# Eight head pairs written out one after another, without the padding at either end, in an attention and feed-forward block

## The chip, the core and the metric

One core of a Trainium2 chip runs the kernel. The metric is the time of one execution on the device in microseconds (us). A profile is one further execution, recorded by the hardware: TensorE appears as PE (its weight loads as PEld), VectorE as DVE, ScalarE as ACT, GpSimd as POOL and SyncE as SP; a small q behind an engine's name means its sequencer.

## What is computed

A layer on 2048 tokens of 256 numbers, in float32: a latent attention with 16 heads, then a feed-forward block with weights stored as whole numbers, each with a layer norm before and behind it and a residual.

```python
# x: (1, 2048, 256)
q = (ln(x) @ wq.T).reshape(B, S, 16, 192)            # 128 without, 64 with rotation (rope)
kv_lat, k_pe = split(ln(x) @ wkv_a.T, [64, 64])
q_lat = einsum('bshd,hdc->bshc', q_nope, wkv_b_h[:, :128])
kv_cache = rmsnorm(kv_lat, kv_norm_w)                # one latent of 64 for all heads
scores = (q_lat . kv_cache + rope(q_pe) . rope(k_pe)) * 192 ** -0.5   # causal
out_lat = einsum('bsht,btc->bshc', softmax(scores), kv_cache)
out = einsum('bshc,hdc->bshd', out_lat, wkv_b_h[:, 128:])
x = x + ln(out.reshape(B, S, 2048) @ wo.T)
x = x + ln(down(silu(gate(ln(x))) * up(ln(x))))      # 704 hidden units
```

## The kernel before

**Stages.** A setup (about 70 us) normalises the tokens in four groups of 512, turns them, and makes the latent keys and values, which stay on the chip. Then the attention goes through eight pairs of heads (`PAIRS`), some 900 us. The last 200 us are the output projection (`attend`), the layer norms and the feed-forward block, in four chunks of 512 tokens.

**One pair.** A pair has 8 units (`UNITS`); unit j holds the query tiles j and 15 - j, which together need 17 key blocks a head. Each unit has six steps, three a head, so a pair has 48 steps (`STEPS`). A step k goes down a line of engines: PE scores (`score`, L724 to L729, three products for one in full precision), DVE maximum (`maxima`, L1296), ACT exponential (`exponentials`, L1036), ACT rounds to float16 (`high_probs`, shown as L985, the line of the helper `copy`), DVE the rest (`low_probs`, L1303), an SP transpose by DMA of both halves into `probT` (`turn`, L326), and four steps later (`LAG`) PE sums the values (`add_values`, L750 to L752). Score banks rotate over three places.

**Side work.** `plan_attention` lists what else happens at step k: `project` (the queries of the unit two ahead, 12 products), `turn_query`, `absorb` (the next pair's weights, k = 35), `turn_wo`, `value_map` (k = 45, two products at L823, once a pair) and `turn_out`. The SP queue also fetches the next pair's key weights behind the steps 0 to 3 and this pair's value weights behind the steps 4 to 7.

**The loop.** PE, ACT, DVE and POOL run the pairs in a loop on the chip of four rounds with two pairs in the text (`Fori(0, PAIRS // 2)`: L782, L1067, L1318, L518); SP's queue has all eight pairs written out. Because the text is the same in each round, every pair does the same things:

- In the first pair the steps behind by `LAG`, the output of the unit before and the one before that have no real input. So DVE fills `prob16` with ones at the start (L1186), SP turns six pieces of it into `probT` (L313 to L315), POOL clears `norm_out` and `below`, PE adds up those values and turns those outputs, and later real data take their places.
- In the last pair a ninth is prepared: `absorb` at k = 35, `project` for its units 0 and 1 at k = 40 and 46, `turn_query` at k = 44, and its first two score steps at k = 46 and 47, with their maxima and one exponential. SP fetches the last pair's key weights once more.
- Waits in the loop compare a semaphore with a number worked out in a register.

**Behind the loop.** ACT waits for the ropes of all units, the two of the ninth pair with them, before it rounds the first outputs, as the new tiles lie where the old ones lay:

```python
            act.wait_ge(s["roped"], PAIRS * UNITS + 2)          # L1133
            for q in range(PAIRS):
                high_out(q, out_T[:, q, 0:512], max(q - 2, 1))
```

DVE then takes the remainders (`o_lo`, L1468), PE multiplies (`attend`, L844), and between its steps turns the feed-forward weights (`turn_gate_up`, L921), which SP starts to load behind the same waits (L340 to L345, first load L365) and DVE makes floats (`to_float`, L1350).

Of the kernel before, what the change touches and what calls it, by code (L numbers as in the profile page):

```python
# [18 lines left out]
P = 128  # L19
# [10 lines left out]
D = 256  # L30
KT = D // P
# [62 lines left out]
def build(nc, x, wq, wkv_a, wkv_b, wo, kv_norm_w, wq_gate, s_gate, wq_up, s_up, wq_down, s_down,  # L94
# [3 lines left out]
    LAST = PAIRS * UNITS - 1  # L98
    assert STEPS % SCORE_SLOTS == STEPS % PROB_SLOTS == STEPS % TURN_SEMS == 0

    def turned_in(p, k):

        return 16 * (p * (STEPS // TURN_SEMS) + k // TURN_SEMS + 2)
# [7 lines left out]
    with ctx:  # L111
# [127 lines left out]
        with ExitStack() as passing:  # L239
# [22 lines left out]
            gmap_ok projected qn_ok roped q_turned q_hi_ok q_lo_ok scored slots_full  # L262
# [11 lines left out]
        def _(sp):  # L274
# [37 lines left out]
            sp.wait_ge(s["slots_full"], 1)  # L312
            for k in range(-TURN_SEMS, 0):  # L313
                a, w = 2 * steps[k]["at"], 2 * steps[k]["nb"]
                sp.dma_start_transpose(probT[:, a:a + w, :], split_of(k, 2)).then_inc(s[f"turned{k % TURN_SEMS}"], 16)  # L315
            sp.wait_ge(s["pad_ok"], 1)

            def turn(p, k):

                a, w = 2 * steps[k]["at"], 2 * steps[k]["nb"]  # L320
                sp.wait_ge(s["split_lo"], p * STEPS + k + 3)

                last = max(steps[k]["users"])
                if p * STEPS + last >= -LAG:
                    sp.wait_ge(s["valued"], p * STEPS + last + LAG + 2)
# [12 lines left out]


            sp.wait_ge(s["exped"], PAIRS * STEPS + 1)  # L340
            sp.wait_ge(s["maxed"], PAIRS * STEPS + 2)
            sp.wait_ge(s["q_lo_ok"], PAIRS * UNITS + 1)
            sp.wait_ge(s["roped"], PAIRS * UNITS + 2)
            sp.wait_ge(s["gmap_ok"], PAIRS)
            sp.wait_ge(s["w_split"], PAIRS + 1)  # L345
# [46 lines left out]
        def _(pool):  # L392
# [77 lines left out]
            def weigh(r, u, link):  # L470
                pool.wait_ge(s["weight_ok"], u + 2)
                pool.wait_ge(s["raw_ok"], u + 2)
# [4 lines left out]
            def scale(r, u, link):  # L477
                pool.wait_ge(s["inverse_ok"], u + 2)
# [10 lines left out]
            LEAD = 1 + 2  # L489
            PER = 8 + 1 + 1 + 8 * 4  # L490
            count = [0]

            def first_link(ins):
# [7 lines left out]
            first_link(None)  # L501
# [1059 lines left out]
```

## Time and profile before

| | |
|---|---|
| median of three runs | 1167.48 us (1167.05 to 1169.2) |
| the profiled execution | 1169.36 us, its span 1167.6 us |
| PE busy | 1046.6 us, 90% of the span |
| DVE busy | 899.2 us, 77% |
| ACT busy | 791.4 us, 68% |
| POOL busy | 568.6 us, 49% |
| the DMA queue of SP | 160.92 MB, 80.3% of 16 engines |

The profile is read as a time line: the program's line number, the engine, what it writes and reads, and in brackets how long the engine sat idle before it and what ended that. A matmul's length in such a row overlaps the next one's; the chain's rows give the distance from start to start.

### The profile page before, as it was taken

What the parts mean: (1) busy time and instruction counts of PE and PEld (TensorE: products, weight loads), DVE (VectorE), ACT (ScalarE), POOL (GpSimd) and SP (SyncE); (2) the same over time, 40 slices, a digit from 0 to 9 for tenths busy, and PEclk for the clock granted to TensorE, in tenths of its full rate; (3) what the DMA queues carried; (4) which work ended last, traced back from release to release, by engine and by line L of the source; (5) the groups of instructions that cost most, each with busy time, mean ns of one, the idle gap of its engine ahead of it and who ended that gap; (6) DMA issues with size and microseconds to landing.
All of it is one profiled execution on the core that took longest, in us unless ns stands there. A gap on an engine that the chain in (4) does not pass through costs nothing.

```text
span 1167.6 us, 30622 instructions
## 1 busy us (share of the span) xinstructions
PE 1046.6 (90%) x11217; PEld 865.9 (74%) x11217; DVE 899.2 (77%) x1418; ACT 791.4 (68%) x1230; POOL 568.6 (49%) x996
## 2 busy tenths in 40 slices
PE   3678998999899989988999899889998997799996
PEld 2566887888678867867787788768876886677875
DVE  6667988788688877867888798778886985676674
ACT  1257887787678877867788788778886884433331
POOL 3443555455345544644464455445653552455532
PEclk9889999999999999999999999999999998999998
DMA  7039999999899989997999999999999997001100
GB/s 175 12 72 171 178 165 152 190 180 161 141 182 180 162 161 168 175 148 146 175 177 161 165 180 180 141 168 178 177 158 162 173 168 169 19 1 36 36 10 28
DMA packets 603816, 162.93 MB, mean 140 GB/s; under 512 B 590096, under 2 KB 603408, under 8 KB 603664
## 3 DMA queue, kind: packets, MB, share of 16 engines
q1 hardware_dynamic: 603664, 160.92, 80.3%
q8 instruction: 93, 1.52, 0.5%
q14 instruction: 59, 0.48, 0.1%
HBM read 13.93 MB, written 2.10 MB: 14 GB/s over the span
## 4 chain that ended last, share of the span: by engine, by line
PE 55%; DVE 16%; DMA 13%; issue 10%; POOL 3%; ACT 2%; SPq 1%; ACTq 0%; POOLq 0%; DVEq 0%
DMA probT<-prob 13%; PE scores L724 8%; PE scores L728 8%; PE scores L729 7%; DVE prob L1303 5%; PE latent L750 4%; DVE negmax L1296 4%; PE latent L752 3%; PE latent L751 3%; PE scores L638 3%; PE shared L638 2%; PE shared L639 2%; PE shared L640 2%; PE scores L639 2%; PE scores L640 2%
## 5 line engine op out<-in xcount | busy, mean ns | idle before, releaser
L1296 DVE TENSOR_REDUCE negmax<-scores 128x1 f32<-128x640 f32 (+7 forms) x386 | 349.1, 905 | 166.4 <-PE scores L729 164.4
L1303 DVE TENSOR_TENSOR prob<-prob 128x640 f16<-128x640 f32 (+7 forms) x384 | 363.1, 946 | 0.0
L1036 ACT ACTIVATE prob<-scores,negmax 128x640 f32<-128x640 f32 (+7 forms) x385 | 331.0, 860 | 7.3 <-DVE negmax L1296 5.8
L985 ACT ACTIVATE prob<-prob 128x640 f16<-128x640 f32 (+7 forms) x384 | 309.2, 805 | 15.8 <-issue 4.2
L724 PE MATMUL scores<-kT_hi,q_hi 128*128 128x512 f32 (+2 forms) x691 | 281.5, 407 | 18.2 <-issue 8.4
L750 PE MATMUL latent<-v_hi,probT 128*128 128x65 f16 x2197 | 247.5, 197 | 45.6 <-DMA probT<-prob 45.3
L750 PEld LDWEIGHTS latent<-v_hi,probT 128*128 128x128 f16 x2197 | 199.7, 97 | 100.4 <-DMA probT<-prob 62.1
L728 PE MATMUL scores<-kT_lo,q_hi 128*128 128x512 f32 (+2 forms) x691 | 270.0, 391 | 0.0
L729 PE MATMUL scores<-kT_hi,q_lo 128*128 128x512 f32 (+2 forms) x691 | 247.5, 358 | 0.0
L751 PE MATMUL latent<-v_lo,probT 128*128 128x64 f16 x2197 | 243.9, 193 | 0.0
L752 PE MATMUL latent<-v_hi,probT 128*128 128x65 f16 x2197 | 242.6, 193 | 0.0
L752 PEld LDWEIGHTS latent<-v_hi,probT 128*128 128x128 f16 x2197 | 206.2, 97 | 0.0
L751 PEld LDWEIGHTS latent<-v_lo,probT 128*128 128x128 f16 x2197 | 205.9, 100 | 0.0
L473 POOL TENSOR_TENSOR wsum<-weight,raw_out 128x4 f32<-128x4 f32 x65 | 32.7, 503 | 323.7 <-ACT weight L1052 323.7
L724 PEld LDWEIGHTS scores<-kT_hi,q_hi 128*128 128x128 f32 x691 | 132.2, 191 | 35.3 <-issue 15.0
L729 PEld LDWEIGHTS scores<-kT_hi,q_lo 128*128 128x128 f32 x691 | 132.6, 192 | 15.1
L728 PEld LDWEIGHTS scores<-kT_lo,q_hi 128*128 128x128 f32 x691 | 136.2, 197 | 6.1
L638 PE MATMUL shared<-w_hi,xT_hi 128*128 128x256 f32 x264 | 75.6, 287 | 1.4 <-DVE q_lo L1289 1.4
L479 POOL TENSOR_TENSOR norm_out<-raw_out,inverse 128x128 f32<-128x128 f32 x65 | 26.2, 403 | 103.5 <-DVE inverse L1310 103.5
L639 PE MATMUL shared<-w_lo,xT_hi 128*128 128x256 f32 x264 | 75.3, 285 | 0.0
L640 PE MATMUL shared<-w_hi,xT_lo 128*128 128x256 f32 x264 | 75.0, 284 | 0.0
L985 ACT ACTIVATE qn<-shared 128x512 f32<-128x512 f32 x66 | 39.4, 598 | 50.3 <-PE shared L640 50.0
(193 smaller groups left out, 1887.6 us busy)
## 6 DMA issues: line engine op xcount, KB each, us to landing
probT<-prob SPq DMA_TRANSPOSE x390, 4.3
wqn<-L_attn_wq SPq DMA_DIRECT2D x9, 256.0 KB, 3.5
out_T<-L_attn_x SPq DMA_DIRECT2D x4, 512.0 KB, 4.1
wo_sb<-L_attn_wo SPq DMA_DIRECT2D x16, 128.0 KB, 3.0
x_res<-L_attn_x SPq DMA_DIRECT2D x4, 512.0 KB, 3.5
out<-result SPq DMA_DIRECT2D x8, 256.0 KB, 2.1
wqr<-L_attn_wq SPq DMA_DIRECT2D x18, 64.0 KB, 3.0
w_int<-L_ffn_wq_down SPq DMA_DIRECT2D x2, 352.0 KB, 3.7
```

The source lines that it names most:

```text
L638: pe.matmul(dst, w_h, x_h, start=start, stop=False)
L639: pe.matmul(dst, w_h, x_l, start=False, stop=False)
L724: pe.matmul(dst, qh, kh, start=True, stop=False)
L728: pe.matmul(dst, qh, kl, start=False, stop=False)
L729: return pe.matmul(dst, ql, kh, start=False, stop=True)
L750: pe.matmul(latent[:, c0:c0 + C + 1], probT[:, hi + n], v_hi[:, b, :], start=n == 0, stop=False)
L751: pe.matmul(latent[:, c0:c0 + C], probT[:, hi + n], v_lo[:, b, :], start=False, stop=False)
L752: m = pe.matmul(latent[:, c0:c0 + C + 1], probT[:, lo + n], v_hi[:, b, :], start=False, stop=n == nb - 1)
L985: return act.activation(dst, src, ACT.Copy, **kw)
L1036: act.activation(prob[:, k % PROB_SLOTS, 0:w], scores[:, k % SCORE_SLOTS, 0:w], ACT.Exp, bias=negmax[:, r, part:part + 1]).then_inc(s["exp ...
L1296: dve.tensor_reduce(negmax[:, st["unit"] % 2, st["part"]:st["part"] + 1], scores[:, k % SCORE_SLOTS, 0:st["nb"] * P], AX.X, ALU.max, negat ...
L1303: dve.tensor_tensor(split_of(k, 1), prob[:, k % PROB_SLOTS, 0:w], split_of(k, 0), ALU.subtract)\
```

## The change

PE, ACT, DVE and POOL get the eight pairs written out, and each pair's steps are left out where they have no real input or no reader. Two helpers, `sides` and `finishes`, say which side work stands. The numbers in the waits lose the extra counts.

```diff
+    def sides(p, k):
+        return [(what, j) for what, j in side[k]
+                if (p < PAIRS - 1 or what != "absorb" and (what not in ("project", "turn_query") or j < UNITS))
+                and (p > 0 or j >= 0)]
+    def finishes(p, k):
+        return [(what, j) for what, j in finish[k] if p > 0 or j >= 0]
...
-            sp.wait_ge(s["slots_full"], 1)
-            for k in range(-TURN_SEMS, 0):
-                a, w = 2 * steps[k]["at"], 2 * steps[k]["nb"]
-                sp.dma_start_transpose(probT[:, a:a + w, :], split_of(k, 2)).then_inc(s[f"turned{k % TURN_SEMS}"], 16)
...
-                    if k < 4:
+                    if k < 4 and p < PAIRS - 1:
                         sp.wait_ge(s["absorbed"], p + 1)
-                        load_key_weights(min(p + 1, PAIRS - 1), k)
-                    elif k < 8:
+                        load_key_weights(p + 1, k)
+                    elif 4 <= k < 8:
...
-            sp.wait_ge(s["roped"], PAIRS * UNITS + 2)
+            sp.wait_ge(s["roped"], PAIRS * UNITS)
...
-            pool.memset(norm_out[:, :, :, :, :], 0.0).then_inc(s["norm_ok"], 1)
-            pool.memset(below[:, :, :, :], 0.0).then_inc(s["below_ok"], 1)
...
-            with pe.Fori(0, PAIRS // 2) as two:
-                for p in (two * 2, two * 2 + 1):
-                    reader = [("qn_ok", p * UNITS + 2)]
+            reader = [("qn_ok", 2)]
+            for p in range(PAIRS):
+                for k in range(STEPS):
+                    nk = (k + 2) % STEPS
+                    if p * STEPS + k + 2 < PAIRS * STEPS:
...
+                        score(nk)
+                    before = [what for what, j in sides(p, k)] == ["project"]
+                    if not before and p * STEPS + k >= LAG:
+                        add_values(p, k - LAG)
...
-            act.wait_ge(s["roped"], PAIRS * UNITS + 2)
+            act.wait_ge(s["roped"], PAIRS * UNITS)
...
-            for name in ("ffn_ok", "h_ok", "result_free", "split_lo", "split_lo"):
+            for name in ("ffn_ok", "h_ok", "result_free"):
                 dve.sem_inc(s[name], 1)
-            dve.memset(prob16[:, :], 1.0).then_inc(s["slots_full"], 1)
...
-            with dve.Fori(0, PAIRS // 2) as two:
-                for p in (two * 2, two * 2 + 1):
-                    for k in range(STEPS):
+            for p in range(PAIRS):
+                for k in range(STEPS):
+                    if p * STEPS + k + 2 < PAIRS * STEPS:
```

Where the instructions move, on three engines (`out<-in` by the program's names). PE's rows at the end of the loop's text before: the last value sums, then the branch that goes back to the score of step 2 of the next pair, and behind it the output projection.

```order
L750 MATMUL latent<-v_hi,probT 128x65
L751 MATMUL latent<-v_lo,probT 128x64
L752 MATMUL latent<-v_hi,probT 128x65
L782 REGISTER_ALU
L782 COMPARE_AND_BRANCH
L638 MATMUL scores<-o_hi,gmap_hi 128x512
L639 MATMUL scores<-o_lo,gmap_hi 128x512
```

PE's rows at the same place after, between the second pair and the third.

```order
L735 MATMUL latent<-v_hi,probT 128x65
L733 MATMUL latent<-v_hi,probT 128x65
L734 MATMUL latent<-v_lo,probT 128x64
L735 MATMUL latent<-v_hi,probT 128x65
L707 MATMUL scores<-kT_hi,q_hi 128x512
L711 MATMUL scores<-kT_lo,q_hi 128x512
L712 MATMUL scores<-kT_hi,q_lo 128x512
L707 MATMUL scores<-kT_hi,q_hi 128x512
```

The register row and the branch are gone there, and the score follows the value sums directly.

DVE's first rows before, at the start of the program: `prob` is the ring `prob16`, `stats` the statistics of the first tokens.

```order
L1181 UNCONDITIONAL_BRANCH
L1186 MEMSET prob 128x8704
L1207 BN_STATS stats<-out_T 128x6 x4
L1209 MEMSET pause 128x1
L1211 BN_AGGR meanvar<-stats 128x2 x4
L1213 TENSOR_SCALAR vareps<-meanvar 128x4
```

And after.

```order
L1166 UNCONDITIONAL_BRANCH
L1191 BN_STATS stats<-out_T 128x6 x4
L1193 MEMSET pause 128x1
L1195 BN_AGGR meanvar<-stats 128x2 x4
L1197 TENSOR_SCALAR vareps<-meanvar 128x4
```

The fill of 8704 columns no longer stands ahead of the first statistics; the rest has kept its order.

ACT's rows at the end of the attention before: `qn` takes the queries of the ninth pair's second unit, the last exponential (1024 wide) is that pair's step 0, and `o_hi` is the first work of the output projection.

```order
L985 ACTIVATE prob<-prob 128x1024
L1032 REGISTER_ALU
L1036 ACTIVATE prob<-scores,negmax 128x512
L1020 REGISTER_ALU
L985 ACTIVATE qn<-shared 128x512
L985 ACTIVATE prob<-prob 128x512
L1032 REGISTER_ALU
L1036 ACTIVATE prob<-scores,negmax 128x1024
L1067 REGISTER_ALU
L1067 COMPARE_AND_BRANCH
L985 ACTIVATE o_hi<-out_T 128x512 x5
```

And after, from the rounding of step 46 on, as before.

```order
L968 ACTIVATE prob<-prob 128x1024
L1019 ACTIVATE prob<-scores,negmax 128x512
L968 ACTIVATE prob<-prob 128x512
L968 ACTIVATE o_hi<-out_T 128x512 x5
L968 ACTIVATE wg_hi<-scores 128x2x256
```

One copy, one exponential, the registers and the branch have left; `o_hi` follows the rounding of step 47.

## Rows read from the trace of the kernel before

**Rows 1.** Busy time in a stretch: its us, PE, PEld, DVE, ACT, POOL, clock, DMA share, GB/s.

```profile
902.00:965.00 63.00, 62.59 (x790) 53.09 (x789) 55.66 (x80) 52.99 (x82) 35.95 (x67) 1.00 1.05 170
```

**Rows 2.** Waits, 855 to 902 us (last pair's start): total, times, longest.

```profile
PE latent L750 <- DMA probT<-prob: 7.1, 4, 2.6
```

**Rows 3.** Time line of PE: start, us, line; the value map of each pair.

```profile
175.06 0.70 PE L823 MATMUL shared<-wo_T,wvb 128*128 128x256 f32 x2 [0.16 <-DVE q_lo L1289]
285.06 0.70 PE L823 MATMUL shared<-wo_T,wvb 128*128 128x256 f32 x2 [0.19 <-DVE q_lo L1289]
399.22 0.48 PE L823 MATMUL shared<-wo_T,wvb 128*128 128x256 f32 x1 [0.18 <-DVE q_lo L1289]
511.65 0.48 PE L823 MATMUL shared<-wo_T,wvb 128*128 128x256 f32 x1 [0.16 <-DVE q_lo L1289]
628.35 0.70 PE L823 MATMUL shared<-wo_T,wvb 128*128 128x256 f32 x2 [0.16 <-DVE q_lo L1289]
738.49 0.48 PE L823 MATMUL shared<-wo_T,wvb 128*128 128x256 f32 x1 [0.16 <-DVE q_lo L1289]
852.75 0.70 PE L823 MATMUL shared<-wo_T,wvb 128*128 128x256 f32 x2 [0.16 <-DVE q_lo L1289]
965.49 0.48 PE L823 MATMUL shared<-wo_T,wvb 128*128 128x256 f32 x1 [0.17 <-DVE q_lo L1289]
```

**Rows 4.** Time line of PE where the loop's second round begins.

```profile
294.46 0.79 PE L724 MATMUL scores<-kT_hi,q_hi 128*128 128x512 f32 x1 [3.70 <-issue]
```

**Rows 5.** Time line of DVE at the start of the program.

```profile
3.10 7.31 DVE L1186 MEMSET prob<- 128x8704 f16 x1 [3.10 <-issue]
...
13.50 0.73 DVE L1219 TENSOR_SCALAR prob<-out_T,meanvar,rstd 128x256 f32<-128x256 f32 x2 [0.75 <-POOL rstd L414]
```

**Rows 6.** SP's issue of the first tokens and of the norm weights.

```profile
1.22 0.42 SPq L276 DMA_DIRECT2D out_T<-L_attn_x  x1
4.61 1.11 SPq L302 DMA_DIRECT2D wcol<-L_attn_kv_norm_w  x2
```

**Rows 7.** Those transfers: KB each, us from issue to landing.

```profile
out_T<-L_attn_x SPq DMA_DIRECT2D x1, 512.0 KB, 4.4
...
wcol<-L_attn_kv_norm_w SPq DMA_DIRECT2D x2, 0.2 KB, 3.7
```

**Rows 8.** The chain of waits: start, us, what; first value sums and later side work.

```profile
72.47 0.03 PE latent L751
...
953.72 0.12 PE shared L639
...
963.55 0.48 PE shared L704 x4
```

**Rows 9.** Time line of PE in the absorb of the last pair.

```profile
943.47 0.64 PE L687 MATMUL shared<-wkb,wqn 128*128 128x64 f32 x4
```

**Rows 10.** Time lines at the attention's end, of ACT, DVE, PE and SP.

```profile
969.45 0.60 ACT L985 ACTIVATE qn<-shared 128x512 f32<-128x512 f32 x1 [0.79 <-PE shared L640]
...
970.69 0.87 DVE L1303 TENSOR_TENSOR prob<-prob 128x512 f16<-128x512 f32 x1
...
975.77 2.19 ACT L985 ACTIVATE o_hi<-out_T 128x512 fp32r<-128x512 f32 x4 [4.21 <-POOL qn L426]
...
978.85 0.42 DVE L1350 TENSOR_SCALAR w_flt<-w_int 128x512 f32<-128x512 int32 x1
...
977.27 0.77 PE L638 MATMUL scores<-o_hi,gmap_hi 128*128 128x512 f32 x1 [6.08 <-DVE o_lo L1468]
...
981.98 0.63 PE L921 MATMUL scores<-ident,w_flt 128*128 128x128 f32 x4
...
970.43 3.73 SPq L326 DMA_TRANSPOSE probT<-prob  x2
975.95 2.79 SPq L365 DMA_DIRECT2D w_int<-L_ffn_wq_gate  x6
```

**Rows 11.** DMA queues of the page: packets, MB, share.

```profile
q8 instruction: 93, 1.52, 0.5%
```

More of the change, by code:

```diff
@@ L320, in turn @@
                 a, w = 2 * steps[k]["at"], 2 * steps[k]["nb"]
[L321 to L325, printed above, removed]
+                sp.wait_ge(s["split_lo"], p * STEPS + k + 1)
+                last = p * STEPS + max(steps[k]["users"])
+                if last >= 0:
+                    sp.wait_ge(s["valued"], last + 1)
                 sp.dma_start_transpose(probT[:, a:a + w, :], split_of(k, 2)).then_inc(s[f"turned{k % TURN_SEMS}"], 16)
@@ L741, in add_values @@
                 st = steps[k]
-                if k >= 0 and k % 6 == 0:
-                    pe.wait_ge(s["raw_ok"], p * UNITS + st["unit"] + 1)
+                if k % 6 == 0 and p * UNITS + st["unit"] > 0:
+                    pe.wait_ge(s["raw_ok"], p * UNITS + st["unit"])
                 pe.wait_ge(s[f"turned{k % TURN_SEMS}"], turned_in(p, k))
@@ L788, in _ @@
                         if nk % 6 == 0:
                             pe.wait_ge(s["q_lo_ok"], p * UNITS + steps[nk]["unit"] + 1 + UNITS * (k + 2 == STEPS))
-                        pe.wait_ge(s["exped"], p * STEPS + max(k, 1))
+                        if p * STEPS + k > 0:
+                            pe.wait_ge(s["exped"], p * STEPS + k)
                         score(nk)
-                        before = [what for what, j in side[k]] == ["project"]
-                        if not before:
-                            add_values(p, k - LAG)
@@ L834, in _ @@
+                    if before and p * STEPS + k >= LAG:
+                        add_values(p, k - LAG)
             wide0, wide1 = scores[:, 0], scores[:, 1]
@@ L943, in _ @@
             attend(0, between_first)
-            pe.wait_ge(s["qn_ok"], PAIRS * UNITS + 2)
+            for name, value in reader:
+                pe.wait_ge(s[name], value)
             turn_out(LAST - 1, 0, 0)
@@ L1066, in _ @@
             high_keys(3)
[L1067 to L1070 removed]
+            for p in range(PAIRS):
+                for k in range(STEPS):
+                    high_probs(p, k)
+                    if p * STEPS + k + 1 < PAIRS * STEPS:
                         exponentials((k + 1) % STEPS, p * STEPS + k + 1)
[L1072 to L1090 removed]
@@ new lines, in _ @@
+                    for what, j in finishes(p, k):
+                        if what == "weigh":
+                            take_sums(p * UNITS + j, j % 2)
+                    for what, j in sides(p, k):
+                        if what == "project":
+                            take_queries(j % 2, p * UNITS + j + 1)
+                        elif what == "turn_query":
+                            high_queries(j % 4, p * UNITS + j + 1)
+                        elif what == "turn_wo":
+                            act.wait_ge(s["wo_turned"], p + 1)
+                            copy(wo_T[:, :, :].rearrange("p h n -> p (h n)"), shared[:, :]).then_inc(s["wo_T_ok"], 1)
+                        elif what == "value_map":
+                            act.wait_ge(s["gmapped"], p + 2)
+                            copy(g_f[:, :], shared[:, 0:D], scale=wcol[:, 0:1]).then_inc(s["gmap_sb"], 1)
+                        elif what == "turn_out":
+                            pair = p if j >= 0 else (p + PAIRS - 1) % PAIRS
+                            take_turned(pair, p * UNITS + j, j % UNITS)
```

245 lines of the change are left out of this document (102 added, 143 removed).

## The prediction

> **What bounds the kernel now.** I began with the busy times of long stretches. In the quiet part of the last pair PE is busy for 62.59 of 63.00 us, against 55.66 for DVE and 52.99 for ACT [rows 1]. There PE is the bound: work taken from PE shortens the time about one for one, up to what DVE and ACT have to spare (7 and 10 us in the 63). Next I asked the waits what PE waits for at the start of a pair: the transposes, 7.1 us in four waits in the last pair [rows 2]. So a pair has two regimes, one in which transposes come late and one in which PE is full. The other waits I looked up where the change touches them: at the start of the program, where the loop turns, and behind the attention.
>
> **The loop's turn.** The time line shows what a turn does: PE's first score of the third pair has 3.70 us of idle time ahead of it that nothing in the profile ended [rows 4]. What of this is lost for good I read from a mark once a pair, the value map. Its eight starts are 110.00, 114.16, 112.43, 116.70, 110.14, 114.26 and 112.74 us apart [rows 3]. The second, fourth and sixth hold a turn: mean 115.04. The other four hold none: mean 111.33. The change makes all alike, so each of three turns gives 3.71 us, together 11.1 us. This holds in one number the idle time, a slower clock behind it if there is one, and what is won back later. The bounds are far apart, since the pairs without a turn differ among themselves by 2.7 us: from 114.16 - 112.74 = 1.4 us a turn (4.3) to 116.70 - 110.00 = 6.7 (20).
>
> **The start.** DVE fills the ring from 3.10 to 10.41 us before it touches the tokens [rows 5]. These were issued at 1.22 and landed 4.4 us later, at 5.6 [rows 6, 7]. Without the fill the statistics start at about 5.65 instead of 10.41, 4.8 us earlier. Ahead of the first normalisation (13.50, [rows 5]) DVE also waits for the norm weights: the second of these two issues begins at about 5.1 and lands 3.7 us later, at 8.8 [rows 6, 7]; with the 0.2 us of work behind it this gives 9.1 and a gain of 4.4. All later setup hangs on this line, and the next tokens land long before they are asked for. Term: 4.4, bounds 3.1 (transfers 1.3 us later) and 4.8. The six transposes of filling run beside the setup and nobody waits for them: nothing.
>
> **The first pair.** PE loses four steps of padded values: 21 blocks of three products at 0.03 us [rows 8], 2.0 us, and two small turns. DVE's maxima and remainders are back to back there, so PE is not what ends first. I take 0.3, bounds 0 and 2.0.
>
> **The last pair.** SP no longer fetches 448 KB of key weights at its start. Their DMA time is 0.459 MB at 170 GB/s [rows 1], 2.7 us, in just the regime in which PE waits 7.1 us for transposes [rows 2]. Only the waits behind the loads can shrink: I take 1.5, between nothing and 2.7. The Trainium skill (DMA: Bandwidth & Descriptors, Latency and other measured facts) states an effective 261 GB/s for DMA transposes. By that the engines would have room beside the 170 GB/s seen here, the loads would cost 1.8 us of them, and the sum would be some 0.5 us smaller; the trace shows the engines' share at 1.05 at 170 GB/s [rows 1], so the measured rate decides.
>
> In the full regime PE loses the absorb at k = 35, 1.2 us (the row's four products take up to 0.64, [rows 9]; there are eight and two turns), the project at k = 40, twelve products at 0.12 [rows 8], 1.4 us, and the turn of queries at k = 44, 0.48 [rows 8]. DVE and ACT lose a piece with the first and the last of these, and their 7 to 10 us to spare in 63 [rows 1] are 2.5 or more in the 22 us concerned, so they follow. Term: 3.0, bounds 1.0 (a third, if PE's gaps just open) and 3.2.
>
> In the last two steps stand a project (1.4), two scores, two maxima and an exponential for the ninth pair. Step 47's rounding on ACT waits behind the copy of that project's queries, which takes 0.60 and came 0.79 late. Without both, DVE's last remainder, now from 970.69 to 971.56, ends 1.4 us earlier [rows 10].
>
> **Behind the attention.** ACT sits idle for 4.21 us until POOL has roped the ninth pair's queries, though nobody reads them, and PE for 6.08 us [rows 10]. After the change ACT goes straight on. After the change ACT goes straight on, and PE follows 1.5 us later (975.77 to 977.27, [rows 10]). What ends last then is not this line but the feed-forward weights: SP loads them from 975.95, and the two transposes ahead in its queue end at 974.16. DVE has the first ones as floats at 979.27, 3.3 us behind the loads' start, while PE turned them only at 981.98, because it came late [rows 10]. After the change, with the clock of before: loads from 974.2, floats at 977.5, and PE, waiting, turns them then. 981.98 - 977.5 is 4.5, beside the 1.4 above. Bounds of the two together: 3.0 (only the loads' start) and 7.5 (all of PE's idle time and the last steps). Next late are these loads.
>
> **Sum.** 11.1 + 4.4 + 0.3 + 1.5 + 3.0 + 1.4 + 4.5 = 26.2 us. The profiled execution took 1169.36, 1.8 more than its span and 1.9 more than the median, so the median after should be 1167.5 - 26.2 = 1141.3 us; a profiled execution, 1143.
>
> **Rivals.** *The turns are mostly won back.* If the transposes at a pair's start are what counts, a turn is worth 1.4 and the sum is 19.4: 1148 us. For it: the pair with the shortest turn loses only that against the slowest without. Against: the order is the same for all three turns. Chance 0.12.
>
> *Registers cost more than I say.* Every step has a register sum ahead of a wait; if some lay bare, pairs without a turn would shorten too. At 0.02 us a step, 384 steps, it is 8 us more: 1133 us. Against: 62.59 of 63.00 leaves PE nothing to win [rows 1]; ACT and DVE do their sums while they work. Chance 0.09.
>
> *Start and end give less.* Tokens or weights land later, and each gives half: 5 us less, 1146. Chance 0.08.
>
> *The long text stalls (slower).* A turn costs 3.7 us of waiting, presumably for instructions. If a straight text of some ten thousand products stalled likewise, seven stalls on the path (26.2 / 3.7) would eat the gain, and with one at each of the 93 blocks fetched [rows 11] the kernel would take about 1485 us. Against: these 93 blocks of 16 KB are all of PE's instructions, so before, too, each was fetched when executed, most of them in straight text, and in 63 us of that PE lost 0.4 [rows 1]. Chance 0.02. The Trainium skill (Runtime: NRT & Kernel Launch, Instruction fetch mechanics) says that a taken branch breaks the sequential prefetch, while crossing from block to block is mostly hidden; by that this rival is void, and the trace of before agrees on both counts.
>
> *It does nothing.* If each term came at its lower bound the sum would be 4.3 + 3.1 + 0 + 0 + 1.0 + 3.0 = 11.4: 1156 us. No case inside a measurement's error (0.2%, 2.3 us) follows from rows; 0.02 is left for it.
>
> **Numbers.** The main case has 0.67. Range 1131 to 1150: it takes in the first three rivals, leaves out the stall and all lower bounds at once, and has room above the sum for turns of up to 6.7. Faster by over 0.2%: 0.96; within: 0.02; slower: 0.02.
>
> **What would show it.** In the trace after: the first normalisation starts at 9.1 us; the value maps are 110 to 113 us apart in all seven places, with no unexplained idle time of PE ahead of a score; PE's waits for transposes in the last pair fall below 7.1 us; ACT's first output tile follows step 47 without a wait; PE turns the first feed-forward weights 4.5 us sooner, counted from the last remainder. I am wrong if the value maps stay 115 apart where the turns were, if other idle times of the same kind appear in the straight text, or if PE's gaps in the full regime grow by what PE no longer does.

## The result, and the profile after

The changed kernel took 1129.39 us (median, 1126.81 to 1130.47) beside 1168.27 for the kernel before on the same chip: a ratio of 0.966, 95% interval 0.9637 to 0.9684. One execution of 2436.75 us, more than twice all others, is left out. The direction was as forecast, the size was not: 39 us gained where the sum had 26.2, and 1129.4 lies below the range's lower end of 1131.

The page of the kernel after, busy times and DMA queues:

```profile
PE 1031.6 (91%) x11102; PEld 853.8 (76%) x11102; DVE 889.9 (79%) x1411; ACT 789.8 (70%) x1222; POOL 572.2 (51%) x974
...
q1 hardware_dynamic: 594064, 158.23, 81.0%
q8 instruction: 86, 1.41, 0.5%
...
PE 56%; DVE 19%; DMA 14%; POOL 5%; issue 4%; ACT 2%; SPq 1%; POOLq 0%; DVEq 0%; ACTq 0%
```

PE's busy time fell by 15 us, DVE's by 9, SP's queue carries 2.7 MB less, and the last row, the chain that ended last, has 4% of issue (10% before). The instruction queue moved 86 packets (93 before, [rows 11]): written out, the text is not more to fetch.

The time line of DVE at the start of the program, after:

```profile
5.27 1.40 DVE L1191 BATCH_NORM_STATS2 stats<-out_T 128x6 f32<-128x256 f32 x4 [5.27 <-DMA out_T<-L_attn_x]
...
8.32 0.23 DVE L1248 TENSOR_SCALAR wscale<-wscale 128x128 f32<-128x128 f32 x1 [0.70 <-DMA wcol<-L_attn_kv_norm_w]
8.50 1.38 DVE L1203 TENSOR_SCALAR prob<-out_T,meanvar,rstd 128x256 f32<-128x256 f32 x4
```

The fill is gone, the tokens and then the norm weights are what DVE waits for, as the prediction said, and the first normalisation starts at 8.50 instead of 13.50 [rows 5].

The value map of each pair after, answering to [rows 3] (durations min/median/max in ns, then first start to last start, us):

```profile
L806 PE MATMUL shared<-wo_T,wvb x4: 379/379/483, 167.7 to 168.4; 128*128 128x256 f32 x4
L806 PE MATMUL shared<-wo_T,wvb x4: 379/379/483, 277.9 to 278.7; 128*128 128x256 f32 x4
L806 PE MATMUL shared<-wo_T,wvb x4: 379/379/483, 388.0 to 388.8; 128*128 128x256 f32 x4
L806 PE MATMUL shared<-wo_T,wvb x4: 379/380/483, 497.2 to 497.9; 128*128 128x256 f32 x4
L806 PE MATMUL shared<-wo_T,wvb x4: 379/379/483, 606.9 to 607.7; 128*128 128x256 f32 x4
L806 PE MATMUL shared<-wo_T,wvb x4: 379/380/483, 717.6 to 718.3; 128*128 128x256 f32 x4
L806 PE MATMUL shared<-wo_T,wvb x4: 379/379/483, 827.5 to 828.3; 128*128 128x256 f32 x4
L806 PE MATMUL shared<-wo_T,wvb x4: 379/379/461, 931.1 to 931.8; 128*128 128x256 f32 x4
```

Six of the seven intervals lie between 109.2 and 110.7 us, and the last, the last pair's, is 103.6. So not only the three with a turn became shorter (115.04 to 109.9): the last pair's, without a turn, lost 9.1 us.

PE's waits at the start of the last pair, 821 to 868 us (the stretch of [rows 2], counted back from the last value map), and the busy times behind it, the columns of [rows 1]:

```profile
PE latent L733 <- DMA probT<-prob: 1.6, 2, 0.8
```

```profile
867.00:930.00 63.00, 62.28 (x785) 52.25 (x783) 56.44 (x80) 54.64 (x85) 30.22 (x59) 1.00 1.12 184
```

The waits fell from 7.1 to 1.6 us (2.1 in 830 to 877 us, the stretch counted from the seventh value map); the quiet part stayed full. In two repeats of the same text, further down, the waits at the pair's start are 1.4 and 2.4 us, but PE waits another 2.4 us for transposes in the quiet part and is busy for 60.5 and 60.6 of its 63 us. So the last pair scatters by this much among executions.

The attention's end after, of ACT, DVE, PE and SP, answering to [rows 10]:

```profile
934.33 0.63 ACT L968 ACTIVATE prob<-prob 128x512 f16<-128x512 f32 x1
934.86 2.17 ACT L968 ACTIVATE o_hi<-out_T 128x512 fp32r<-128x512 f32 x4
...
935.37 0.67 DVE L1287 TENSOR_TENSOR prob<-prob 128x512 f16<-128x512 f32 x1
...
942.53 0.43 DVE L1334 TENSOR_SCALAR w_flt<-w_int 128x512 f32<-128x512 int32 x1 [3.14 <-DMA w_int<-L_ffn_wq_gate]
...
937.06 0.73 PE L622 MATMUL scores<-o_hi,gmap_hi 128*128 128x512 f32 x1 [1.85 <-DVE o_lo L1452]
...
943.02 0.66 PE L903 MATMUL scores<-ident,w_flt 128*128 128x128 f32 x4 [0.98 <-DVE w_flt L1334]
...
923.45 15.64 SPq L332 DMA_TRANSPOSE probT<-prob  x8
939.35 3.00 SPq L371 DMA_DIRECT2D w_int<-L_ffn_wq_gate  x6
```

ACT's first output tile follows step 47 at once. The weights are issued behind the transposes, as forecast: 3.98 us behind the start of the last remainder (5.26 before). DVE begins to make floats 3.2 us later, and PE turns them straight away, 7.65 us behind the start of the last remainder instead of 11.29.

**Where the 39 us lie.** Five stretches, by three marks on the time lines: DVE's first maximum, the first value map, the seventh and the eighth. The rows between are kernels of the experiments below; each row is one profiled execution.

| us | to the first maximum | to the first value map | six intervals | last interval | behind it | span |
|---|---|---|---|---|---|---|
| before | 66.8 | 108.2 | 677.7 | 112.7 | 202.1 | 1167.6 |
| written out, padding kept | 65.4 | 107.7 | 662.0 | 111.2 | 202.5 | 1148.8 |
| and the front gone | 62.5 | 106.7 | 657.9 | 108.1 | 201.4 | 1136.6 |
| or the back gone | 67.0 | 108.1 | 661.9 | 104.5 | 199.4 | 1141.0 |
| after | 60.9 | 106.8 | 659.8 | 103.6 | 197.6 | 1128.7 |
| after, again | 62.4 | 106.7 | 657.7 | 104.7 | 197.9 | 1129.5 |
| after, a third time | 61.4 | 106.9 | 656.5 | 105.3 | 196.0 | 1126.0 |
| forecast gain | 4.4 | 0.3 | 11.1 | 4.5 | 5.9 | 26.2 |
| found, before to after | 5.9 | 1.4 | 17.9 | 9.1 | 4.5 | 38.9 |

The last three kernels are the same text: a mark is good to 1 or 2 us, the six intervals to 3 at best.

### The profile page after: what moved, and what is told of

Read it like the earlier page. It is cut to its first block, busy times and chain, and to the rows that moved or that the text cites. A ratio compares the mean times of both kernels' runs of the same rounds, so it can differ in the third digit from the quotient of the medians.

```text
span 1128.7 us, 28358 instructions
## 1 busy us (share of the span) xinstructions
PE 1031.6 (91%) x11102; PEld 853.8 (76%) x11102; DVE 889.9 (79%) x1411; ACT 789.8 (70%) x1222; POOL 572.2 (51%) x974
## 3 DMA queue, kind: packets, MB, share of 16 engines
q1 hardware_dynamic: 594064, 158.23, 81.0%
## 4 chain that ended last, share of the span: by engine, by line
PE 56%; DVE 19%; DMA 14%; POOL 5%; issue 4%; ACT 2%; SPq 1%; POOLq 0%; DVEq 0%; ACTq 0%
DMA probT<-prob 13%; PE scores L707 9%; PE scores L711 8%; PE scores L712 7%; DVE negmax L1280 7%; DVE prob L1287 6%; PE latent L733 4%; PE latent L735 3%; PE latent L734 3%; PE scores L622 3%; PE shared L622 2%; PE shared L623 2%; PE scores L623 2%; PE scores L624 2%; PE shared L624 2%
## 5 line engine op out<-in xcount | busy, mean ns | idle before, releaser
L733 PE MATMUL latent<-v_hi,probT 128*128 128x65 f16 x2176 | 245.2, 198 | 40.3 <-DMA probT<-prob 39.6
L733 PEld LDWEIGHTS latent<-v_hi,probT 128*128 128x128 f16 x2176 | 197.9, 97 | 93.4 <-DMA probT<-prob 53.0
L482 POOL TENSOR_TENSOR norm_out<-raw_out,inverse 128x128 f32<-128x128 f32 x64 | 30.1, 471 | 100.9 <-DVE inverse L1294 100.9
L622 PE MATMUL shared<-w_hi,xT_hi 128*128 128x256 f32 x256 | 73.0, 285 | 1.4 <-DVE q_lo L1273 1.4
L623 PE MATMUL shared<-w_lo,xT_hi 128*128 128x256 f32 x256 | 72.5, 283 | 0.0
L624 PE MATMUL shared<-w_hi,xT_lo 128*128 128x256 f32 x256 | 72.4, 283 | 0.0
```

The lines of the kernel that those rows point to most:

```text
L622: pe.matmul(dst, w_h, x_h, start=start, stop=False)
L623: pe.matmul(dst, w_h, x_l, start=False, stop=False)
L733: pe.matmul(latent[:, c0:c0 + C + 1], probT[:, hi + n], v_hi[:, b, :], start=n == 0, stop=False)
```

## The experiments

Times are medians, ratios to the kernel before on the same chip with their 95% intervals.

### Writing out alone, and the number of turns

The six intervals had gained 17.8 us where the sum had 11.1. Three theories: a turn costs 5.9 us instead of 3.7 (A); the other 6.7 us are something else in the text of the loop, such as sums in registers (B); or they belong to the padding (C). Three kernels keep the padding of the kernel before: one without turns, one with one, one with seven (before has three).

```diff
-            with pe.Fori(0, PAIRS // 2) as two:
-                for p in (two * 2, two * 2 + 1):
+            if True:                                # unrolled_padded
+                for p in range(PAIRS):
...
+            with pe.Fori(0, PAIRS // 4) as four:    # loop_of_four
+                for p in (four * 4, four * 4 + 1, four * 4 + 2, four * 4 + 3):
...
+            with pe.Fori(0, PAIRS) as one_:         # loop_of_one
+                for p in (one_ * 1,):
```

> The kernel before with its eight pairs written out and nothing else: the padding in front, the ninth pair, the fill and the last pair's second fetch of key weights all stay. No turn is left. Theory A (a turn costs more than the 3.71 us read from the pairs, and registers cost nothing): the pairs from the first value map to the seventh shortened by 17.8 us from before to after, so this kernel should take 1168.3 - 17.8 = 1150.5 us. Theory B (a turn costs the 3.71 us read, the remaining 6.7 us are something else in the written-out text, such as waits without register sums): the same 1150.5, told apart by the loops of four and of one. Theory C (the 6.7 us are no part of the loop but of the padding): 1168.3 - 11.1 = 1157.2 us.

> The kernel before with four pairs in the loop's text and two rounds: one turn, all waits of the loop still against registers, padding as before. Theory A (5.9 us a turn, registers nothing): 1150.5 + 5.9 = 1156.4 us. Theory B (3.7 us a turn, 6.7 us once for registers): 1150.5 + 6.7 + 3.7 = 1160.9 us. Theory C (3.7 us a turn and nothing else): 1157.2 + 3.7 = 1160.9 us too, but then the written-out kernel with padding takes 1157.

> The kernel before with one pair in the loop's text and eight rounds: seven turns, else as before. Theory A (5.9 us a turn): 1168.3 + 4 x 5.9 = 1191.9 us. Theories B and C (3.7 us a turn): 1168.3 + 4 x 3.7 = 1183.1 us. In the trace the value maps are evenly apart, each with one turn.

Measured: no turn 1151.27 us, 0.9888 (0.9848 to 0.9928); one turn 1158.92, 0.9929 (0.9904 to 0.9954); seven 1178.41, 1.0093 (1.0061 to 1.0125). So three turns are worth 13.1 us (1.12% of 1167.5; interval 8.4 to 17.7), and seven turns over none 2.05%, 24 us or 3.4 a turn. PE's waits in the kernel with seven:

```profile
PE latent L750 <- DMA probT<-prob: 40.8, 43, 2.0
PE scores L724 <- issue: 23.6, 7, 3.5
```

Seven idle times of 3.4 us that nothing in the profile ended: one a turn. The instruction queue of the page, without a turn, with one and with seven (three turns: 93, [rows 11]):

```profile
q8 instruction: 87, 1.43, 0.5%
```

```profile
q8 instruction: 89, 1.46, 0.5%
```

```profile
q8 instruction: 101, 1.65, 0.6%
```

87, 89, 93 and 101 packets are two more for each turn, of 16 KB each. So a turn fetches text again that straight text does not. That the idle time is the wait for it is likely, but no row joins the two.

The value maps of the kernel with seven turns are all 114.6 to 115.1 us apart:

```profile
176.69 1.13 PE L823 MATMUL shared<-wo_T,wvb 128*128 128x256 f32 x4 [0.20 <-DVE q_lo L1289]
...
291.41 1.13 PE L823 MATMUL shared<-wo_T,wvb 128*128 128x256 f32 x4 [0.17 <-DVE q_lo L1289]
...
406.01 1.13 PE L823 MATMUL shared<-wo_T,wvb 128*128 128x256 f32 x4 [0.17 <-DVE q_lo L1289]
```

The kernel without turns has 110.4 on average over all seven, beside 114.8, so a turn costs its own interval 4.4 us (the profiled execution with seven turns was the longest of its five, 1183.68 us). Of the intervals that I had taken as free of turns, 112.43 and 112.74 stand right behind a turn; in the text without turns the same two are 109.7 and 111.2. They were not a clean base, though the third that stands behind a turn, 110.14, is no longer than its counterpart (110.9). The kernel with one turn shows the same: 109.9, 110.2, 110.1, then 114.4 with the turn, then 112.4, 111.6 and 110.7.

None of the theories fits all three times. The kernel without turns is nearer to A and B (1150.5) than to C (1157.2), but its interval does not part them; against C speak the six intervals, which are 15.7 us shorter with the padding kept. The one with one turn lies between A (1156.4) and the others (1160.9). The one with seven lies below both forecasts (1191.9 and 1183.1): by the times the first three turns cost 4.4 us each, give or take 1.5, and the next four 2.7, give or take 0.9. A turn of 5.9 us is out.

### Registers without turns

The rival said that sums in registers ahead of waits cost time. This kernel is written out with the padding, but each pair's number is a register set to 0 plus a constant, so that every wait keeps its sum.

```diff
+            zero = pe.snap(zero_, min_val=0, max_val=1)
+            if True:
+                for q_ in range(PAIRS):
+                    p = zero + q_
```

> The kernel before with its eight pairs written out, but each wait of the pairs still compares with a sum made from a register that holds zero (some 500 register sums each on PE, ACT and DVE); no turn, padding as before. It stands against the written-out kernel with padding (1151.3 us). Theory A (registers cost nothing, a turn costs about 5): 1151.3 us. Theory B (the first turn took 7.6 us, the four from three to seven only 2.8 each, so some 4 us are a cost of having registers at all): 1155.5 us.

Measured 1152.43 us, 0.9888 (0.985 to 0.9926), the ratio of the kernel without registers. The registers cost nothing that shows, within some 6 us, which just leaves out the 8 us of the rival. The sums did run: the trace holds 30501 instructions beside 28663. The six intervals of the profiled execution take 666.9 us, 5 more than without registers, and the later ones reach 112.3 us with no turn anywhere: intervals of 112 us alone prove no effect of a turn.

### The back: the ninth pair

The changed kernel with the ninth pair's preparation, its key loads and the waits behind the attention put back; then the same with the key loads alone; then the reverse, the padded kernel written out with only the back gone.

```diff
-                if (p < PAIRS - 1 or what != "absorb" and (what not in ("project", "turn_query") or j < UNITS))
-                and (p > 0 or j >= 0)]
+                if p > 0 or j >= 0]                          # ninth_pair_back
...
-                    if k < 4 and p < PAIRS - 1:
+                    if k < 4:                                # ninth_pair_back, key_loads_back
...
-            act.wait_ge(s["roped"], PAIRS * UNITS)
+            act.wait_ge(s["roped"], PAIRS * UNITS + 2)       # ninth_pair_back
```

> The changed kernel with the ninth pair's preparation put back (absorb, two projects, one turn of queries, two scores, two maxima, one exponential, two ropes, and the waits on them behind the attention), and with it the last pair's key loads. By my prediction 3.0 + 1.4 + 4.5 us for the preparation and 1.5 for the loads: 1129.4 + 10.4 = 1139.8 us. By the marks of the profiles (2 to 3 us in the last pair's second half beside 4 to 7 behind it): 1137 to 1140 us. Rival (the preparation hides behind the transposes and the late waits cost nothing, as the feed-forward weights set the pace): 1131 us.

> The changed kernel, with one piece put back: in the last pair SP fetches the key weights (four transfers, 448 KB) behind the steps 0 to 3, as before. Theory D (these loads delay the transposes and cost 6.3 us, what the first three units of the last pair gained): 1129.4 + 6.3 = 1135.7 us, with the distance of the last two value maps near 110 in place of 103.6. My prediction's 1.5 us: 1130.9 us, distance 105. Rival E (the last pair's start gained by chance of how the transposes fell, since other pairs differ by 3 us among themselves): 1129.4 us, distance within 1 of 103.6.

> The kernel written out with the front kept (the fill of ones, six transposes of it, the values and outputs of a pair ahead of the first) and only the back gone (ninth pair's preparation, its key loads, last two steps). With it the runs are a square: written out with both 0.9888 of before, front gone alone 0.9791, both gone 0.966. If the two parts simply add, this takes 0.9888 - (0.9791 - 0.966) = 0.976 of before (1139), which makes the back worth some 15 us and the front some 11. My prediction's sum (back 8.9 and 1.5, front 4.7) says 1141 and 0.978. Rival, that each part gains only once the other is gone: 1145 or more, 0.981 or more.

Measured: 1140.15 us, 0.9791 (0.9764 to 0.9818), with the ninth pair; 1128.9, 0.9676 (0.9637 to 0.9715), with its key loads alone; 1143.08, 0.9801 (0.9775 to 0.9827), with only the back gone. The changed kernel's three ratios average 0.9669. So the back is worth 1.22% with the front gone, 14.2 us, and 0.87% with the front there, 10.2 us; each has some 4 to 6 us of uncertainty, and the spans of the profiled executions say 8.5 and 7.8. My 10.4 lies in the middle. The key loads alone change no time that can be measured (0.8 us, give or take 5, so my 1.5 is not excluded), though in the last pair's start PE waits longer with them (1.6 without), and the last interval is 106.8 us instead of 103.6 to 105.3:

```profile
PE latent L733 <- DMA probT<-prob: 4.8, 3, 2.2
```

In its quiet part PE waits for no transpose. With the 2.4 us that the two repeats of the changed kernel wait there, these come to 3.8 and 4.8 us for the whole pair, as much or nearly as much as with the key loads: what goes at the pair's start can come back later.

### The front: fill, transposes, values

The changed kernel with the fill put back; with the fill and the six transposes of it, and the waits of SP and ACT on them; and the kernel with only the back gone, less PE's values of the pair ahead (the sums of that padding are then whatever the bank holds).

```diff
+            dve.memset(prob16[:, :], 1.0)                    # fill_back, front_turns_back
...
+            for k in range(-TURN_SEMS, 0):                   # front_turns_back
+                a, w = 2 * steps[k]["at"], 2 * steps[k]["nb"]
+                sp.dma_start_transpose(probT[:, a:a + w, :], split_of(k, 2)).then_inc(s[f"turned{k % TURN_SEMS}"], 16)
...
+                if p * STEPS + k < 0:                        # front_no_values
+                    pe.sem_inc(s["valued"], 1)
+                    return
```

> The changed kernel with the fill of the probabilities (one DVE memset at the start, 13.5 us in the trace of before) put back, and nothing else of the front. By my prediction the start is worth 4.4 us (3.1 to 4.8): about 1133, 0.970 of before. If the front's worth of 11 us all comes from the fill: 1138, 0.975. If the start is hidden behind loads: 1128, 0.966.

> The changed kernel with the fill and the six transposes of it on SP put back (no padded values, weights or outputs of a pair ahead of the first). If the transposes hold up the transfers behind them (SP's queue at the start), it takes more than the fill alone: some 1137 (0.974), and the first interval or those of pairs 1 to 6 lengthen. If they cost nothing: the time of the fill alone, within 1.5 us.

> The kernel with only the back gone (1143, 0.9801 of before), less the four steps of values that have no input: PE counts their semaphore up instead of multiplying, so the sums of that padding are whatever the bank holds, and everything real is as before. Of the front's worth of 12 to 15 us the fill gave 4.1 and the six transposes 5.3; the rest, 5 us, lies in the values, the weights and outputs of a pair ahead and POOL's two clears. If it is PE's values (2.0 us of products by my rows, taken at 0.3): 1139 to 1141. If it is the weights and outputs on ACT, POOL and PE: 1143, no change.

(The 13.5 us in the first of these is where the first normalisation began before; the fill itself took 7.31, [rows 5].)

Measured: fill 1132.4 us, 0.9701 (0.9678 to 0.9724); fill and transposes 1137.86, 0.9746 (0.972 to 0.9772); no values 1136.92 (1136.22 to 1143.02), 0.9749 (0.9722 to 0.9775). From 0.9669 the fill makes 3.8 us, give or take 3, the term of 4.4 within its error. From there the transposes make 5.3 us, give or take 4, which I had at nothing; the rest of the front, up to 0.9801, makes 6.4. Leaving only the values out takes 0.0052 off the 0.9801, 6.1 us give or take 4, so by the times most of this rest is PE's padded values. The spans of the profiled executions do not show it (1141.2 without the values, 1141.0 with them), but without the values the profiled one was the longest of six, 1143.02 beside 1136.22 to 1139.84. How 2.0 us of products would cost 6 stays open.

The transposes do run beside the setup. The stretch from 20 to 30 us with the fill and the transposes, and with the fill alone:

```profile
20.00:30.00 10.00, 5.70 (x19) 3.80 (x19) 6.39 (x19) 2.22 (x3) 6.58 (x10) 1.00 1.10 239
```

```profile
20.00:30.00 10.00, 5.69 (x19) 3.79 (x18) 6.40 (x19) 2.22 (x3) 6.59 (x10) 1.00 0.09 31
```

The first moves 239 GB/s where the second moves 31, and the engines are as busy in both. The one difference that I find is later: the second and third unit of the first pair, timed by DVE's first maximum of each, take 31.8 us with the transposes and 29.8 with the fill alone. In all eight kernels with these six transposes (and unmoved loads) the two units took 30.5 to 32.1 us, in all six executions without them 29.8 to 30.2. Where the weight loads are moved (the last two sections of the experiments) the difference is gone: 25.0 us with the six transposes, 25.4 to 26.4 without. So the delay goes together with the loads behind the steps 0 to 7; how transposes that have long ended bring it about no run shows.

### The same kernel again

> The changed kernel again, unaltered, as the measure for the others of this call: 1129.4 us. If its last two value maps are not 103.6 but 105 to 107 us apart, as with the key loads put back, the short distance seen first was chance.

> The changed kernel a third time, beside the three above and on their chip: how far builds and places on the chip move the same kernel. So far 1129.4 and 1125.7; I expect 1125 to 1130, 0.966 of before.

1125.69 us, 0.9666 (0.9637 to 0.9694), and 1129.29, 0.968 (0.9646 to 0.9713), beside 1129.39 and 0.966 at first: the same text differs by 0.3%, so a difference of two kernels below 3 us is not told by these runs.

### The loads that stand between the transposes

After the change PE still waits 39.6 us for transposes (45.3 before), some 36 of them in the first three units of each pair, where SP's queue holds eight loads of the pair's weights. The next kernels move these loads and nothing else.

```diff
-                    if k < 4 and p < PAIRS - 1:
+                    if 22 <= k < 22 + 4 and p < PAIRS - 1:        # loads_late: keys 22-25, values 26-29
...
+                    if k in (10, 14, 18, 22) and p < PAIRS - 1:   # loads_spread: keys; values at 27, 31, 35, 38
...
+                    if k in (37, 39, 41, 43) and p + 2 < PAIRS:   # loads_pair_ahead: keys; values at 22, 24, 26, 28
+                        sp.wait_ge(s["absorbed"], p + 2)
+                        load_key_weights(p + 2, (37, 39, 41, 43).index(k))
```

(In the last of these the first pair also fetches the second pair's keys, behind its steps 14, 16, 18 and 20.)

> The changed kernel, with SP's weight fetches moved in every pair from the steps 0 to 3 (keys) and 4 to 7 (values) to the steps 22 to 25 and 26 to 29, where PE is full and transposes are not late. Theory D (the fetches delay the transposes at a pair's start, and that sets the 44 us its first three units take, against 38 in the quiet part): 4 to 6 us a pair from seven pairs, 1129.4 - 35 = 1095 us, with the value maps near 105 us apart. Rival E (the transposes are late there by their own size, blocks of 8 and 8 and 1, and not by the fetches): within 5 us of 1129.4, with the value maps still near 110 apart.

> The changed kernel with the key and value loads of each pair moved from behind the transposes of steps 0 to 7 to behind those of steps 10, 14, 18, 22 (keys) and 27, 31, 35, 38 (values). Bunched at 22 to 29 they gave 1103 (0.947), and the unit with the value loads took 1.3 us longer than without. If the gain comes from the transposes of units 0 to 2 being free of loads and the bunching costs 1.3 us a pair, spreading gives 1103 - 10 = 1093 to 1103. Rival, that each load costs its transposes the same wherever it stands behind one: nearer 1125.

> The changed kernel with the value weights behind the transposes of steps 22, 24, 26, 28 and the key weights fetched one pair earlier, behind steps 37, 39, 41, 43, where PE has three pieces of side work and transposes have most room. Eight loads bunched at 22 to 29 cost unit 5 of each pair 1.3 us (13.9 against 12.6; in the last pair, with four loads, 12.6). If that was the bunching of both, it vanishes: 1103 - 7 * 1.3 = 1094, pairs of 104.2. Rival, that loads delay the transposes behind them wherever they stand: units 6 and 7 grow from 13.9 and 14.4 instead, 1103 again.

Measured: 1102.98 us, 0.9469 (0.9442 to 0.9497); spread 1104.27, 0.9465 (0.944 to 0.949); keys a pair ahead **1099.59**, 0.9419 (0.9393 to 0.9444). All beat both kernels. Beside the changed kernel on the same chip the first is 23 us faster (1125.69) and the last 30 (1129.29). PE's waits over the whole execution, in the changed kernel and in the one with the loads late:

```profile
PE latent L733 <- DMA probT<-prob: 39.6, 37, 2.5
```

```profile
PE latent L733 <- DMA probT<-prob: 13.4, 20, 1.2
```

26 us of these waits less and 23 us of time, with the same 158.23 MB in the queue. Part of the difference shows in another wait: PE's wait for queries roped by POOL grew from 5.0 to 9.1 us. The first three units of a pair take 38.4 us instead of some 44. Spreading did not gain over bunching; a pair ahead the intervals are 104.8 to 105.7, where I expected 104.2, and the time 1094.

### The loop with the loads late

Does a turn cost more than its idle time because late transposes and loads fall out of step? The kernel before, loop and padding and all, with its loads behind steps 22 to 29 as in the kernel above.

> The kernel before, loop and padding and all, with each pair's loads behind the transposes of steps 22 to 29. It asks where a turn's time goes. In the trace of before a turn's pair is 4.4 us longer than the pairs of the kernel written out, but the pairs behind a turn are longer too (112.4 against 110.2), so three turns cost 15 to 18 us by the marks, where my sum had 11.1. Theory: a turn stops PE for some 3.7 us, and the rest is that transposes and loads, already late in the first units of a pair, get out of step. Then with the loads away from there the pairs without a turn show 105.5 in every place, those with one 109 to 109.5, and the kernel takes 1103 + 15 (front) + 11 (back) + 11 (turns) = 1140. Rival, that a turn costs 5 us or more of its own: 110.5 or more in a turn's pair, and 1146.

Measured 1133.5 us, 0.9722 (0.969 to 0.9754): less than either theory had. PE at the turn into the fifth pair:

```profile
504.35 0.79 PE L724 MATMUL scores<-kT_hi,q_hi 128*128 128x512 f32 x1 [3.99 <-issue]
```

The intervals are 106.3, **110.7**, 105.7, **112.4**, 106.8, **109.0**, 105.8, those with a turn in bold: 4.5 us more than those without (110.7 against 106.2). The turn's price in its own interval is the one seen in the loop of one, so it does not come from the loads.

The three turns differ, and the clock that TensorE was granted differs with them. Here are 20 us from 5 us behind the value map ahead of each turn, in the columns of [rows 1], and the second place once more in the text without turns and with the loads late:

```profile
283.20:303.20 20.00, 16.34 (x190) 12.96 (x187) 12.67 (x21) 12.70 (x20) 8.46 (x17) 0.91 0.99 122
499.70:519.70 20.00, 16.01 (x168) 12.80 (x164) 11.50 (x19) 11.77 (x19) 7.35 (x17) 0.83 0.74 110
718.80:738.80 20.00, 16.70 (x205) 13.50 (x202) 14.46 (x23) 14.62 (x24) 10.10 (x20) 1.00 0.97 129
```

```profile
487.20:507.20 20.00, 19.05 (x241) 15.45 (x238) 17.55 (x28) 17.31 (x26) 15.14 (x24) 1.00 0.96 159
```

PE stood idle for 3.66, 3.99 and 3.30 us at the three turns; behind them the granted clock was 0.91, 0.83 and 1.00 over the 20 us, which means some of that time at the level of 1.2 GHz in the first two. These intervals are 4.5, 6.2 and 2.8 us longer than those without a turn. A share of 0.09 or 0.17 of 20 us at full pace is 1.8 or 3.4 us (an estimate from these rows), and by about that the first two exceed the third. So by these rows a turn costs its idle time and, where the clock falls behind it, that as well; no run varies the clock alone. In the written-out kernel with its padding and in the one with its loads late the clock is 1.00 behind all seven value maps. In the kernel before it was 0.91, 0.83 and 0.91 behind the turns, and its intervals with a turn stand in that order too: 114.16, 116.70, 114.26. The relation rests on these six turns. The loop of one does not show it: its intervals are 114.6 to 115.1 at 0.83 as at 0.91.

The intervals behind a turn are now 105.7, 106.8 and 105.8, beside 106.3 ahead of all turns, where before they were 112.4, 110.1 and 112.7 beside 110.0. That would fit an aftermath of a turn that goes with the loads' old place, but it is not shown: the kernel with registers has intervals of 112.2 and 112.3 without any turn, and in the loop of one each pair follows a turn and none takes over 115.1.

All of the change's parts together, which took 39 us off the kernel before, are worth 2.53% here (0.9722 less 0.9469), 29.5 us give or take 5. By the marks the six intervals give 17.7 us again (17.9 before to after); what shrank is the last interval's gain, 3.7 us instead of 9.1.

## Why the prediction was wrong

**The start: right.** 4.4 forecast; the first normalisation came 5.0 sooner (8.50), and the fill put back costs 3.8.

**The six transposes and the first pair: the step that failed most.** The prediction said: "The six transposes of filling run beside the setup and nobody waits for them: nothing", and took 0.3 for the rest of the padding. The observation holds, the price does not: 5.3 us by the runs for the transposes and 6.4 for the rest, together 11.7, give or take 4, where the sum had 0.3. With the fill, the front is worth 11.3 us (0.9888 to 0.9791) to 15.4 (0.9801 to 0.9669), and the sum had 4.7: 7 to 11 of the missing 12.7 us are here. By the marks it lies in small amounts all over the execution, 3 us ahead of the first maximum (where the fill is), 1 up to the first value map, 4 over the six intervals, 3 in the last (the last two hardly above their scatter), of which only the first two have a place that a row shows. Why the transposes cost anything stays open.

**The turns: right in kind, too small by the marks.** 3.71 a turn and 11.1 in all; the runs give 13.1 (8.4 to 17.7, so 11.1 is not excluded) and the marks 15.7 for the six intervals. The step that missed is the base: the mean of the pairs without a turn, 111.33, held 112.43 and 112.74, which are 2.7 and 1.6 us above the same intervals of the text without turns, be it by the turn ahead of them or by scatter. With 110.3 from the six intervals of the kernel written out, the three intervals give 14.1. The slower clock behind a turn, which the prediction left inside its one number, is there and is part of the price; it can also be why the turns' intervals lay 2.5 us apart. The Trainium skill (Runtime: NRT & Kernel Launch, Instruction fetch mechanics) says that a taken branch breaks the sequential prefetch and that a straight text mostly hides its crossings: seven turns showed seven idle times of 3.4 us and fourteen more blocks fetched, and the straight text no such idle time ahead of a score. The long text does not stall, and the slower rival is void.

**The last pair: too small by the marks, its parts not told apart.** The back as a whole was sized right: 10.4 with what follows the attention, and 10.2 to 14.2 by the runs. But for the last interval the sum had 4.5, and 9.1 was found (7.4 in the third execution), of which 1.6 came with the turns (112.7 to 111.2) and the rest is spread over front and back. Key loads at 1.5: PE's waits in the last pair's start fell from 4.8 to 1.6 without them, but no time followed that could be measured, and in the repeats most of these waits came back in the quiet part. The Trainium skill (DMA: Bandwidth & Descriptors, Latency and other measured facts) has transposes at an effective 261 GB/s; alone beside the setup the queue moved 239 at a share of 1.10, in the quiet part of the attention's last pair 184 at 1.12, so there the measured rate still decides.

**Behind the attention: 5.9 forecast, 4.5 found.** The chain is the forecast one: no wait of ACT, loads sooner, floats behind them, PE waiting for these. The last remainder came 1.0 sooner against the value map (1.4 forecast), and PE turned the first weights 3.6 sooner behind it (4.5 forecast). Of the 0.9 missing there, 0.5 is the loads' issue, 3.98 us behind the last remainder's start where the forecast had 3.5, and 0.3 the floats, ready 3.6 us behind the issue instead of 3.3.

**The rivals.** Registers cost nothing that shows, and the turns were not won back. The range had wide bounds for the turns (4.3 to 20), but 0 and 2.0 for the padding of the first pair, and nothing at all for its transposes; its lower end was too high mostly for that.

## What to carry to other kernels

To price a repeating stall, take the base from a text without the stall, and look at the granted clock behind it: with the loads out of the way, stalls of 3.3 to 4.0 us took 2.8 to 6.2 us of time, the dearer ones with a lower clock behind them. Work that nobody waits for is not thereby free: six transposes beside the setup were worth 5 us, give or take 4, and with the rest of the first pair's padding some 12. And when an engine waits for a queue, look at what else stands in it: moving eight loads a pair away from where transposes come late gave 23 to 30 us, on top of the 39 us of the whole change, for a few numbers in the text.

## What the runs showed of the hardware

Unexpected was TensorE's clock in the setup. The same setup text in two kernels (after, and with the ninth pair back), 30 to 60 us, columns as in [rows 1]:

```profile
30.00:60.00 30.00, 18.49 (x75) 15.20 (x76) 17.16 (x43) 7.31 (x11) 15.25 (x28) 0.66 0.00 1
```

```profile
30.00:60.00 30.00, 18.40 (x70) 14.99 (x71) 17.20 (x44) 6.76 (x11) 14.91 (x28) 0.91 0.00 0
```

The granted clock was 0.66 in the one and 0.91 in the other, so between the levels of 1.2 and 2.4 GHz in different shares; yet the first maximum came at 60.9 in the first and at 62.5 in the second. Eight profiled executions have this setup text. Three have 0.66 to 0.67 and the first maximum at 59.7 to 61.4 us, one 0.79 and 62.1, four 0.91 and 62.4 to 62.5; PE was busy for 18.3 to 19.0 us of the 30 in all. So the slower clock did not lengthen the setup. Why it goes with the earlier first maximum no run shows.
